# Dummy arithmetic on all four engines at the start of an attention and expert block, three filler products ahead of the second pair's keys, and reordered queues

## The chip, the cores and the metric

One Trainium2 chip, all 8 cores. Each core computes one image of the batch of 8, with its own launch of the same program and nothing exchanged between cores. The metric is the device time of the slowest core in microseconds.

Four engines work on data: TensorE (PE; its weight loads are shown apart as PEld), VectorE (DVE), ScalarE (ACT) and GpSimd (POOL). SyncE (SP) issues most transfers.

## The reference

The input `x` is 8 images of 256 channels and 32 x 32 places (1024 tokens). Per image:

```
x = x + attention(layernorm_over_channels(x))       # eps 1e-6
    Q = elu(wq x + bq) + 1;  K = elu(wk x + bk) + 1;  V = (wv x + bv) / L     (8 heads of 32)
    KV = K^T V;  Z = 1 / (Q . sum(K) + 1e-6);  out = wo (Q KV Z) L + bo
t = tokens(x);  n = layernorm(t)                     # eps 1e-5
    g = softmax(n W_gate + b_gate) - 0.25 * sigmoid(n W_thr + b_thr)
    w = max(g, 0) / sum(max(g, 0))
x = t + sum over 8 experts of w_e * (n W_exp[e] + b_exp[e])
```

## The kernel before

The 1024 tokens are 8 tiles of 128; two tiles make a pair, so there are 4 pairs. Every engine has its own queue, written out by hand as a list of calls at the end of its block; an engine does its list strictly in order and waits at semaphores (`wait_ge`). There is no planner: the order of the list is the schedule.

Stage 1, keys and queries (the first third of the span). SyncE loads the key weights, the images of the four pairs (`x_in`, channels on partitions) and the token form (`x_tok`), then the other weights. TensorE multiplies nine dummy products (`warm_up`), of which the last seven use a tile of varied numbers, `varied`, written by GpSimd's iota. Then it projects the keys of the pairs, with the two products that spread biases over the partitions (`spread_biases`, `p_bkq` and `p_bog`) in between, sums keys times tokens (`add_keys`), projects queries, and forms the 256 x 256 state (`sum_keys`, `form_kv`, `form_mix`). VectorE takes token statistics (`input_stats`) and applies bias and the elu map. GpSimd turns variance into a scale (`scale_input`), and adds the output bias to the tokens (`add_bias`). ScalarE normalises tokens into `n1` (`normalise`), takes exponentials, and copies the key sums out of PSUM (`products_out`, tile `xk`).

The expert weights are used as two parts of reduced precision. ScalarE writes the high part (`experts_high(n)`, tile `we_hi`, for n = 0 to 7), and then VectorE (n = 0, 2, 4) or GpSimd (the others) the low part (`experts_low(n)`, tile `we_lo`).

Stage 2 (from about 33 us) is a loop over the 8 tiles on each engine (`step(s)`). TensorE holds the products of gate and experts, 24 to 28 records of 128 x 512 a tile.

The transition is what the change touches most. TensorE's list there is: `add_keys(3)`, `sum_keys`, `form_kv`, `project_queries(2, 1)`, `form_mix`, `project_queries`, `turn_queries(0)`, `project_queries(3, 1)`, `attend(0)`, `project_queries`, `turn_tokens(0)`, `attend(1)`, `gate(0)`, and then the steps. `turn_tokens(0)` (L1048) waits for `x2`, which VectorE's `residual(0)` (L743) writes. `residual(0)` waits for `attend(0)` and for `mean1`, which `input_means` (L659) writes from ScalarE's `output_bias` (L463). VectorE's list there is: `experts_low(0)`, `queries_map(1)`, `experts_low(2)`, `experts_low(4)` (L645), `dot_queries(0)` (L701), `mask_kv`, `denominator_sums(0)`, `invert_denominators(0)`, `scale_queries(0)` (L726, tile `qz`), `denominator_sums(1)`, `queries_in(2)`, `invert_denominators(1)`, `mix_low` (L749), `residual(0)`. GpSimd's is: `experts_low(1)`, `experts_low(3)`, `dot_queries(1)`, `experts_low(5)`, `(6)`, `(7)` (all L338). ScalarE's is: `experts_high(0..2)`, `queries_exp(1)`, `experts_high(3)`, `(4)`, `output_weight_means`, `products_out` (L505), `output_weights`, `key_sums_out` (L500), `experts_high(5)`, `mix_out`, `experts_high(6)`.

Of the kernel before, what the change touches and what calls it, by code (L numbers as in the profile page):

```python
# [12 lines left out]
P = 128  # L13
# [19 lines left out]
EXPERT_BANKS = 3  # L33
WARM_UP = 9
FLAT = 2
B_COLS = 3 * C + E + 1
B_ROW = P - 1
GATE_OPS = 8
# [28 lines left out]
def build(nc, x_cm, x_tm, wk, wq, wv, wv_last, wo, b_rows, w_gated, b_exp, out):  # L67
    ctx = ExitStack()
    with ctx:
        def sb(name, shape, dt=F32):  # L70
            return ctx.enter_context(nc.sbuf_tensor(name, shape, dt))
# [4 lines left out]
        def sem(name):  # L76
            return ctx.enter_context(nc.semaphore(name))

        def f32(ap):
            return ap.bitcast(F32)  # L80

        ident = sb("ident", [P, P])
        ones = sb("ones", [P, P])
        varied = sb("varied", [P, P], mybir.dt.int32)
        mask = sb("mask", [P, K2, P])
        zeros = sb("zeros", [P, E])
        neg_one = sb("neg_one", [P, 1])
# [113 lines left out]
        tm_loaded = [sem(f"tm_loaded{p}") for p in range(PAIRS)]  # L201
        y_stored = sem("y_stored")
        const_set, ones_set, pad_set = sem("const_set"), sem("ones_set"), sem("pad_set")
        varied_set = sem("varied_set")
        w_pair_set, w_mean_done, w_set_in = sem("w_pair_set"), sem("w_mean_done"), sem("w_set_in")
        wo_mean, wo_set, bo_mean_set = sem("wo_mean"), sem("wo_set"), sem("bo_mean_set")
        bias_spread, bias_set = sem("bias_spread"), sem("bias_set")
# [1 line left out]
        we_lo_dve, we_lo_gp = sem("we_lo_dve"), sem("we_lo_gp")  # L209
        sums1_set, stats1_set, var1_set, rstd1_set = sem("sums1_set"), sem("stats1_set"), sem("var1_set"), sem("rstd1_set")  # L210
        shift1_set, mean1_set, n1_set, x_res_set = sem("shift1_set"), sem("mean1_set"), sem("n1_set"), sem("x_res_set")
        k_projected, k_t_set, k_exp_set, k_set = sem("k_projected"), sem("k_t_set"), sem("k_exp_set"), sem("k_set")
        centre_out, k_centred = sem("centre_out"), sem("k_centred")
        keys_added = sem("keys_added")
# [20 lines left out]

        def flat(ap):
            return ap.rearrange("p k l -> p (k l)")

        def heads(ap):
            return ap.rearrange("p t (h d) -> p (t h) d", h=HEADS)  # L240
# [46 lines left out]
        def _(gp):  # L287
# [24 lines left out]
            def scale_input(p):  # L312
                gp.wait_ge(stats1_set, 2 * p + 2)
                gp.tensor_scalar(var1[:, pair(p)], stats1[:, pair(p), 1], EPS_LN1, 1.0, ALU.add, ALU.mult).then_inc(var1_set, 1)  # L314
                gp.wait_ge(var1_set, p + 1)
                gp.tensor_tensor(rstd1[:, pair(p)], var1[:, pair(p)], neg_half[:, 0:2], ALU.pow).then_inc(rstd1_set, 1)  # L316
                gp.wait_ge(rstd1_set, p + 1)
                for t in (2 * p, 2 * p + 1):
                    gp.tensor_scalar(shift1[:, t:t + 1], stats1[:, t, 0:1], rstd1[:, t:t + 1], -1.0,  # L319
                                     ALU.mult, ALU.mult).then_inc(shift1_set, 1)  # L320

            def value_weights():
                gp.wait_ge(ld_wv, 16)
# [4 lines left out]
            def add_bias(p):  # L328
                if p == 0:
                    gp.wait_ge(bias_set, 2)  # L330
                gp.wait_ge(tm_loaded[p], 16)
                gp.tensor_tensor(x_res[:, pair(p)], x_tok[:, pair(p)], b_o.unsqueeze(1).to_broadcast([P, 2, C]),  # L332
                                 ALU.add).then_inc(x_res_set, 1)
# [61 lines left out]
            def step(s):  # L395
# [18 lines left out]
                if s < TILES - 1:  # L414
                    add_pair(s)

            scale_input(0)
            scale_input(1)
            add_bias(0)
            scale_input(2)  # L420
            scale_input(3)
            add_bias(1)
            value_weights()
            experts_low(1)
            experts_low(3)
# [12 lines left out]
        def _(act):  # L438
# [127 lines left out]
            def step(s):  # L566
                if s > 0:
                    weights_out(s - 1)
                    scale_seventh(s - 1)
                if 0 < s < TILES - 1:  # L570
                    gate_exp(s)
                if real(s + 1):
                    tokens_high(s + 1)
                if s % 2 == 0 and real(s + 2):
                    queries_out(s // 2 + 1)
                if s < TILES - 1:
                    scale_pair(s)
                if s > 0:
                    bias_out(s - 1)
                if s == TILES - 2:  # L580
                    gate_exp(s + 1)
                if real(s + 2):
                    token_power(s + 2)
                if s == TILES - 1:
                    weights_out(s)

            key_centres()
            projection_biases()
            normalise(0)
            keys_exp(0)  # L590
            other_biases()
            normalise(1)
            output_bias()
            keys_exp(1)
            biases_high()
            normalise(2)
            keys_exp(2)
            normalise(3)
            keys_exp(3)
            queries_exp(0)  # L600
            experts_high(0)
            experts_high(1)
            experts_high(2)
            queries_exp(1)
            experts_high(3)
            experts_high(4)
            output_weight_means()
            products_out()
            output_weights()
            key_sums_out()  # L610
            experts_high(5)
            mix_out()
            experts_high(6)
# [13 lines left out]
        def _(dve):  # L627
# [224 lines left out]
            def last_step_of_all():  # L852
# [18 lines left out]
                add_last(6, p_sixth, 4)  # L871
                add_last(7, expert_columns(t, 7), 5, to=y[:, t])

            dve.memset(cen_n[:, :], -1.0 / C).then_inc(ones_set, 1)
            dve.memset(ones[:, :], 1.0).then_inc(ones_set, 1)
            weight_pairs(0)
            weights_in(0)
            input_stats(0)
# [7 lines left out]
            keys_out(1)  # L886
            input_stats(3)
            keys_map(1)
            input_means()
            keys_out(2)  # L890
            keys_out(3)
            queries_in(0)
# [4 lines left out]
            experts_low(0)  # L897
            queries_map(1)
            experts_low(2)
            experts_low(4)  # L900
            dot_queries(0)
            mask_kv()
            denominator_sums(0)
            invert_denominators(0)
            scale_queries(0)
            denominator_sums(1)
            queries_in(2)
            invert_denominators(1)
            mix_low()
            residual(0)  # L910
            tokens_low(0)
            residual(1)
# [9 lines left out]
        def _(pe):  # L922
# [11 lines left out]
            def warm_up(n):  # L934
                all_ones = nc.const_aps.tensor(1.0, [P, P], F32)
                for _ in range(FLAT):
                    pe.matmul(p_kv[:, 0:P], all_ones, all_ones, start=True, stop=True)  # L937
                pe.wait_ge(varied_set, 1)
                for _ in range(n - FLAT):
                    pe.matmul(p_kv[:, 0:P], f32(varied[:, :]), f32(varied[:, :]), start=True, stop=True)  # L940

            def spread_biases(to, at):
                pe.wait_ge(ones_set, 2)
# [33 lines left out]
            def add_keys(p):  # L977
                if p == 0:
                    pe.wait_ge(const_set, ROW_CONSTS)
                pe.wait_ge(n1_set, 2 * p + 2)  # L980
                pe.wait_ge(k_set, p + 1)
                for c in (1, 0):
                    for t in (2 * p, 2 * p + 1):
                        last = pe.matmul(xk_banks[c][:, 0:C], n1[:, t, half(c)], k_o[:, t], start=t == 0, stop=t == TILES - 1)  # L984
                    if p == PAIRS - 1:
                        last.then_inc(keys_added, 1)
# [172 lines left out]
            weight_means(0)  # L1159
            project_first_keys(1)  # L1160
            spread_biases(p_bkq, slice(0, 2 * C))
            project_keys(1)
            spread_biases(p_bog, slice(2 * C, B_COLS))
            project_keys(2)
            project_keys(3, 1)
            weight_means(1)
# [79 lines left out]
```

## Time and profile before

| | us |
|---|---|
| runs | 94.06, 93.84, 94.18 (median 94.06) |
| profiled execution, its own time | 94.02 |
| its span, core 6 (slowest), first to last instruction | 92.2 |
| spans of cores 0 to 7 | 91.4, 91.6, 91.7, 92.2, 91.6, 91.7, 92.2, 92.0 |
| mean granted TensorE clock of the cores | 0.994 to 1.000 |

Busy time on core 6: TensorE 87.6 us, its weight loads 75.6, VectorE 70.9, GpSimd 59.0, ScalarE 45.1. Transfers fill the first 22 us and are rare afterwards. A row of the timeline has its start in us from the span's start, its length, the engine and line, the operation with output and inputs, the shape and the count of instructions that it joins; in brackets stands the idle time before it and what ended it.

### The profile page before, as it was taken

How to read it: one execution, taken by the hardware profiler on the slowest of the kernel's cores; microseconds unless marked ns; L12 is line 12 of the kernel's file. 1: busy time of each engine (PE TensorE's matmuls, PEld its weight loads, DVE VectorE, ACT ScalarE, POOL GpSimd, SP SyncE). 2: the span in 40 equal slices, each digit the busy share in tenths (PEclk: the TensorE clock that was granted, in tenths of full speed). 3: DMA queues.
4: the chain of work that ended last, by engine and by line, in shares of the span. 5: the costliest groups of instructions: out<-in, count | busy, mean ns of one | idle time of the engine just before them, and what ended most of it. 6: DMA issues, size and time to landing. Idle time of an engine off the chain costs nothing.

```text
span 92.2 us, 1718 instructions; the slowest of 8 cores (91.4 to 92.2 us)
## 1 busy us (share of the span) xinstructions
PE 87.6 (95%) x474; PEld 75.6 (82%) x474; DVE 70.9 (77%) x230; ACT 45.1 (49%) x133; POOL 59.0 (64%) x122
## 2 busy tenths in 40 slices
PE   6999999999979999999999999999999999999960
PEld 6977878888768778898888889889889789788850
DVE  1107399999998869989798889785886775888880
ACT  0002975999977866540745172265184264372200
POOL 6701529896827989730569999699928638649600
PEclk9999999999999999999999999999999999999998
DMA  2979999993000000000000100101000101001011
GB/s 31 294 165 305 313 282 241 296 329 125 0 4 14 0 0 0 0 0 7 0 0 0 57 0 0 57 4 64 0 0 16 41 0 56 0 0 64 0 60 57
DMA packets 4235, 6.64 MB, mean 72 GB/s; under 512 B 417, under 2 KB 1665, under 8 KB 4226
## 3 DMA queue, kind: packets, MB, share of 16 engines
q1 hardware_dynamic: 4224, 6.53, 23.8%
q8 instruction: 4, 0.07, 0.3%
q14 instruction: 5, 0.04, 0.2%
q10 hardware_dynamic: 2, 0.00, 0.0%
HBM read 5.49 MB, written 1.05 MB: 71 GB/s over the span
## 4 chain that ended last, share of the span: by engine, by line
PE 76%; ACT 8%; DVE 6%; POOL 4%; issue 2%; DVEq 0%; POOLq 0%
PE bank L925 61%; PE bank L940 3%; ACT we_hi L473 3%; ACT n L484 2%; DVE acc_last L858 2%; PE bank L1048 2%; PE bank L1021 2%; POOL rstd L316 2%; POOL x_res L332 1%; PE bank L937 1%; ACT k_e L491 1%; POOL shift L319 1%; PE bank L1115 1%; PE bank L997 1%; DVE bank L677 1%
## 5 line engine op out<-in xcount | busy, mean ns | idle before, releaser
L925 PE MATMUL bank<-we_hi,n_hi 128*128 128x512 f32 (+2 forms) x82 | 22.7, 358 | 0.0
L925 PE MATMUL bank<-we_hi,n_lo 128*128 128x512 f32 (+2 forms) x82 | 21.7, 346 | 0.0
L925 PE MATMUL bank<-we_lo,n_hi 128*128 128x512 f32 (+2 forms) x82 | 21.7, 345 | 0.0
L925 PEld LDWEIGHTS bank<-we_hi,n_lo 128*128 128x128 f32 x82 | 14.1, 188 | 2.2 <-DVE n_lo L759 0.2
L925 PEld LDWEIGHTS bank<-we_lo,n_hi 128*128 128x128 f32 x82 | 14.2, 188 | 2.0
L806 DVE SCALAR_TENSOR_TENSOR acc<-bank,w_scale,acc 128x256 f32<-128x256 f32 x28 | 13.5, 481 | 0.8 <-PE bank L925 0.3
L925 PEld LDWEIGHTS bank<-we_hi,n_hi 128*128 128x128 f32 x82 | 13.2, 189 | 1.0
L526 ACT ACTIVATE square<-x 128x256 f32<-128x256 f32 x8 | 3.3, 418 | 12.8 <-DVE x L743 12.8
L388 POOL TENSOR_TENSOR triple<-bias_sum,x_in 128x256 f32<-128x256 f32 x7 | 5.2, 738 | 5.2 <-ACT x_in L564 5.1
L338 POOL TENSOR_TENSOR we_lo<-we_raw,we_hi 128x512 fp32r<-128x512 f32 (+1 forms) x5 | 7.2, 1438 | 1.3 <-ACT we_hi L473 1.2
L531 ACT ACTIVATE n_hi<-bank 128x256 fp32r<-128x256 f32 x8 | 3.1, 384 | 9.6 <-PE bank L1048 9.4
L925 PE MATMUL bank<-q_w,x_in 128*128 128x256 f32 x32 | 7.7, 379 | 0.0
L984 PE MATMUL bank<-k_o,n 128*128 128x256 f32 x32 | 7.2, 379 | 0.0
L984 PEld LDWEIGHTS bank<-k_o,n 128*128 128x128 f32 x32 | 6.1, 190 | 0.8
L925 PEld LDWEIGHTS bank<-q_w,x_in 128*128 128x128 f32 x32 | 5.9, 190 | 0.7
L376 POOL TENSOR_TENSOR pair_sum<-x_in 128x256 f32<-128x256 f32 x7 | 5.2, 736 | 1.2 <-ACT x_in L547 1.2
L393 POOL TENSOR_TENSOR y<-acc,triple 128x256 f32<-128x256 f32 x7 | 5.2, 736 | 1.0
L925 PE MATMUL bank<-k_w,x_in 128*128 128x256 f32 x24 | 5.7, 379 | 0.0
L314 POOL TENSOR_SCALAR var<-stats 128x2 f32<-128x2 f32 x4 | 0.8, 212 | 7.3 <-DVE stats L654 7.2
L479 ACT ACT_TABLE_LOAD x1 | 1.3, 1283 | 8.7 <-DVE stats L654 8.7
L925 PEld LDWEIGHTS bank<-k_w,x_in 128*128 128x128 f32 x24 | 4.6, 190 | 1.1 <-issue 0.4
L345 POOL TENSOR_TENSOR q_dot<-q_o,k_sum 128x512 f32<-128x512 f32 x3 | 3.8, 1281 | 2.5 <-ACT k_sum L500 2.3
(137 smaller groups left out, 201.2 us busy)
## 6 DMA issues: line engine op xcount, KB each, us to landing
we_raw<-in_w_gated SPq DMA_DIRECT2D x3, 512.0 KB, 11.7
x_in<-in_x_cm SPq DMA_DIRECT2D x4, 256.0 KB, 6.3
x_tok<-in_x_tm SPq DMA_DIRECT2D x4, 256.0 KB, 7.2
out_x<-y SPq DMA_DIRECT2D x8, 128.0 KB, 1.9
we_raw<-in_w_gated SPq DMA_DIRECT2D x1, 522.0 KB, 9.2
wkq_t<-in_wk SPq DMA_DIRECT2D x1, 256.0 KB, 2.7
wkq_t<-in_wq SPq DMA_DIRECT2D x1, 256.0 KB, 7.7
wv_t<-in_wv SPq DMA_DIRECT2D x1, 256.0 KB, 7.7
```

The costliest lines, as they stand in the source:

```text
L338: gp.tensor_tensor(we_lo[:, k, cols], we_raw[:, k, cols], f32(we_hi[:, k, cols]), ALU.subtract).then_inc(we_lo_gp, 1)
L345: gp.tensor_tensor(q_dot[:, p % 2], q_o[:, pair(p)], k_sum[:, :].unsqueeze(1).to_broadcast([P, 2, C]), ALU.mult).then_inc(q_dot_gp, 1)
L376: gp.tensor_tensor(pair_sum[:, :], scaled[:, t % 2, 0], scaled[:, t % 2, 1], ALU.add).then_inc(pair_set, 1)
L388: gp.tensor_tensor(triple[:, :], bias_sum[:, :], b_term[:, t % 2], ALU.add).then_inc(triple_set, 1)
L393: gp.tensor_tensor(y[:, t], acc[:, t % 2], triple[:, :], ALU.add).then_inc(y_set, 1)
L473: act.activation(we_hi[:, k, padded(GROUPS[g])], we_raw[:, k, padded(GROUPS[g])], ACT.Copy).then_inc(we_hi_set, 1)
L526: act.activation(square[:, :], x2[:, i], ACT.Square, accum_out=power[:, i:i + 1]).then_inc(power_set, 1)
L531: act.activation(flat(n2_hi[:, t % 2]), p_tn[:, 0:C], ACT.Copy).then_inc(n2_hi_set, 1)
L806: dve.scalar_tensor_tensor(acc[:, i], psum, w_scale[:, i, e:e + 1], acc[:, i] if base is None else base, ALU.mult, ALU.add).then_inc(acc_s ...
L925: m = pe.matmul(to, a, b, start=first and n == 0, stop=last and n == len(terms) - 1)
L940: pe.matmul(p_kv[:, 0:P], f32(varied[:, :]), f32(varied[:, :]), start=True, stop=True)
L984: last = pe.matmul(xk_banks[c][:, 0:C], n1[:, t, half(c)], k_o[:, t], start=t == 0, stop=t == TILES - 1)
```

## The change

A new 128 x 128 tile `noise` is made on VectorE from `varied`: (varied - 1.5) x 4, so numbers of both signs up to about 2. TensorE's warm-up uses it in place of `varied`. VectorE, ScalarE and GpSimd each do dummy work on it, read four times over as 128 x 512, into tiles that nothing reads: three products on VectorE, six squares on ScalarE, two products on GpSimd, each engine waiting for the one before. TensorE does three more such products (128 columns) ahead of `project_keys(1)`, into a bank that `project_keys(1)` then overwrites.

In the queues: the second bias product, `add_bias(0)` and `(1)`, and `other_biases` move up; `normalise(3)` goes from ScalarE to GpSimd; `output_bias`, `biases_high` and `experts_high(4)` move down on ScalarE, `experts_high(3)` up by one; on VectorE `experts_low(4)` and `input_means` move down.

```diff
+FILL = 3
+IDLE_DVE, IDLE_ACT, IDLE_GP = 3, 6, 2
...
+        def spread_noise():
+            return noise[:, :].unsqueeze(1).to_broadcast([P, 4, P])
...
+            def normalise(p):
+                gp.wait_ge(shift1_set, 2 * p + 2)
+                for t in (2 * p, 2 * p + 1):
+                    gp.tensor_scalar(n1[:, t, 0:C - 1], x_tok[:, t, 0:C - 1], rstd1[:, t:t + 1], shift1[:, t:t + 1],
+                                     ALU.mult, ALU.add).then_inc(n1_gp, 1)
...
+            gp.wait_ge(noise_set, 1)
+            for n in range(IDLE_GP):
+                need(gp, idle_gp_done, n)
+                gp.tensor_tensor(idle_gp[:, :, :], spread_noise(), spread_noise(), ALU.mult).then_inc(idle_gp_done, 1)
             scale_input(0)
+            add_bias(0)
             scale_input(1)
-            add_bias(0)
+            add_bias(1)
             scale_input(2)
             scale_input(3)
-            add_bias(1)
+            normalise(3)
             value_weights()
...
+                if s == 0:
+                    biases_high()
...
+            act.wait_ge(noise_set, 1)
+            for n in range(IDLE_ACT):
+                need(act, idle_act_done, n)
+                act.activation(idle_act[:, :, :], spread_noise(), ACT.Square).then_inc(idle_act_done, 1)
             key_centres()
             projection_biases()
+            other_biases()
             normalise(0)
             keys_exp(0)
-            other_biases()
             normalise(1)
-            output_bias()
             keys_exp(1)
-            biases_high()
             normalise(2)
             keys_exp(2)
-            normalise(3)
             keys_exp(3)
             queries_exp(0)
             experts_high(0)
             experts_high(1)
             experts_high(2)
+            experts_high(3)
             queries_exp(1)
-            experts_high(3)
-            experts_high(4)
             output_weight_means()
             products_out()
             output_weights()
             key_sums_out()
+            experts_high(4)
+            output_bias()
             experts_high(5)
...
+            dve.wait_ge(varied_set, 1)
+            dve.tensor_scalar(noise[:, :], f32(varied[:, :]), -1.5, 4.0, ALU.add, ALU.mult).then_inc(noise_set, 1)
             dve.memset(cen_n[:, :], -1.0 / C).then_inc(ones_set, 1)
             dve.memset(ones[:, :], 1.0).then_inc(ones_set, 1)
+            dve.wait_ge(noise_set, 1)
+            for n in range(IDLE_DVE):
+                need(dve, idle_dve_done, n)
+                dve.tensor_tensor(idle_dve[:, :, :], spread_noise(), spread_noise(), ALU.mult).then_inc(idle_dve_done, 1)
             weight_pairs(0)
...
             keys_map(1)
-            input_means()
             keys_out(2)
...
             experts_low(2)
-            experts_low(4)
             dot_queries(0)
             mask_kv()
             denominator_sums(0)
             invert_denominators(0)
             scale_queries(0)
+            experts_low(4)
             denominator_sums(1)
             queries_in(2)
             invert_denominators(1)
             mix_low()
+            input_means()
             residual(0)
...
-                pe.wait_ge(varied_set, 1)
+                pe.wait_ge(noise_set, 1)
                 for _ in range(n - FLAT):
-                    pe.matmul(p_kv[:, 0:P], f32(varied[:, :]), f32(varied[:, :]), start=True, stop=True)
+                    pe.matmul(p_kv[:, 0:P], noise[:, :], noise[:, :], start=True, stop=True)
+
+            def fill(to, n):
+                for _ in range(n):
+                    pe.matmul(to, noise[:, :], noise[:, :], start=True, stop=True)
...
-                pe.wait_ge(n1_set, 2 * p + 2)
+                if p == PAIRS - 1:
+                    pe.wait_ge(n1_gp, 2)
+                else:
+                    pe.wait_ge(n1_set, 2 * p + 2)
...
             spread_biases(p_bkq, slice(0, 2 * C))
+            spread_biases(p_bog, slice(2 * C, B_COLS))
+            fill(k_banks[1][:, 0:P], FILL)
             project_keys(1)
-            spread_biases(p_bog, slice(2 * C, B_COLS))
             project_keys(2)
```

## Rows read from the trace of the kernel before

**Rows 1.** The page: its first line, busy times, GpSimd's slices, the chain by engine.

```profile
span 92.2 us, 1718 instructions; the slowest of 8 cores (91.4 to 92.2 us)
PE 87.6 (95%) x474; PEld 75.6 (82%) x474; DVE 70.9 (77%) x230; ACT 45.1 (49%) x133; POOL 59.0 (64%) x122
...
POOL 6701529896827989730569999699928638649600
...
PE 76%; ACT 8%; DVE 6%; POOL 4%; issue 2%; DVEq 0%; POOLq 0%
```

**Rows 2.** Timeline of TensorE on core 6, from the second bias to the keys.

```profile
10.34 0.61 PE L946 MATMUL bank<-b_pad,ones 128*128 128x265 f32 x2
10.79 2.75 PE L925 MATMUL bank<-k_w,x_in 128*128 128x256 f32 x12
13.59 0.67 PE L953 MATMUL bank<-w_pair,cen_n 128*128 128x256 f32 x2
14.10 1.03 PE L925 MATMUL bank<-k_w,x_in 128*128 128x256 f32 x4
...
20.14 5.34 PE L984 MATMUL bank<-k_o,n 128*128 128x256 f32 x24
```

**Rows 3.** Timeline of TensorE on core 6, sum of keys to the first turn.

```profile
26.17 0.70 PE L990 MATMUL bank<-xk,last_row 128*128 128x256 f32 x2 [0.69 <-ACT xk L505]
26.71 1.05 PE L997 MATMUL bank<-xk,wv_t 128*128 128x128 f32 x8
27.60 1.03 PE L925 MATMUL bank<-q_w,x_in 128*128 128x256 f32 x4
...
33.42 0.20 PEld L1048 LDWEIGHTS bank<-ident,x 128*128 128x128 f32 x2 [0.33 <-DVE w_row L745]
```

**Rows 4.** Timeline of ScalarE on core 6.

```profile
8.68 1.28 ACT L479 ACT_TABLE_LOAD   x1 [8.68 <-DVE stats L654]
...
15.97 0.40 ACT L463 ACTIVATE bo_copy<-b_og 128x256 f32<-128x256 f32 x1
...
16.43 0.69 ACT L491 ACTIVATE k_e<-bank,neg_one 128x512 f32<-128x512 f32 x1
...
19.52 1.09 ACT L484 ACTIVATE n<-x_tok,shift,rstd 128x255 f32<-128x255 f32 x2
...
27.98 0.62 ACT L473 ACTIVATE we_hi<-we_raw 128x512 fp32r<-128x512 f32 x1
```

**Rows 5.** Timeline of VectorE and GpSimd on core 6, 27 to 33 us.

```profile
26.98 0.69 DVE L701 TENSOR_TENSOR q_dot<-q_o,bank 128x512 f32<-128x512 f32 x1
...
29.36 0.69 DVE L726 TENSOR_TENSOR qz<-q_o,z 128x512 f32<-128x512 f32 x1
29.39 1.80 POOL L338 TENSOR_TENSOR we_lo<-we_raw,we_hi 128x512 fp32r<-128x512 f32 x1
...
31.14 1.27 POOL L338 TENSOR_TENSOR we_lo<-we_raw,we_hi 128x512 fp32r<-128x512 f32 x1
...
31.99 0.98 DVE L749 TENSOR_TENSOR mix_lo<-mix,mix_hi 128x516 fp32r<-128x516 f32 x1 [0.20 <-ACT mix_hi L520]
...
32.89 0.47 DVE L743 SCALAR_TENSOR_TENSOR x<-bank,mean,x_res 128x256 f32<-128x256 f32 x1
```

**Rows 6.** The same timeline, the low parts ahead of it.

```profile
24.61 1.27 POOL L338 TENSOR_TENSOR we_lo<-we_raw,we_hi 128x512 fp32r<-128x512 f32 x1 [0.42 <-ACT we_hi L473]
...
25.27 1.17 DVE L645 TENSOR_TENSOR we_lo<-we_raw,we_hi 128x512 fp32r<-128x512 f32 x1
...
26.36 0.68 DVE L645 TENSOR_TENSOR we_lo<-we_raw,we_hi 128x512 fp32r<-128x512 f32 x1
```

**Rows 7.** First key products of core 0, of core 6, and VectorE's means.

```profile
4.73 1.11 PE L925 MATMUL bank<-wkq_t,x_in 128*128 128x256 f32 x4
...
4.81 1.82 PE L925 MATMUL bank<-wkq_t,x_in 128*128 128x256 f32 x4
...
17.76 0.22 DVE L659 TENSOR_SCALAR mean<-stats,bo_mean 128x8 f32<-128x8 f32 x1
```

More of the change, by code:

```diff
@@ L84, in build @@
         varied = sb("varied", [P, P], mybir.dt.int32)
+        noise = sb("noise", [P, P])
+        idle_dve, idle_act, idle_gp = (sb(n, [P, 4, P]) for n in ("idle_dve", "idle_act", "idle_gp"))
         mask = sb("mask", [P, K2, P])
@@ L203, in build @@
         const_set, ones_set, pad_set = sem("const_set"), sem("ones_set"), sem("pad_set")
-        varied_set = sem("varied_set")
+        varied_set, noise_set = sem("varied_set"), sem("noise_set")
+        idle_dve_done, idle_act_done, idle_gp_done = sem("idle_dve_done"), sem("idle_act_done"), sem("idle_gp_done")
         w_pair_set, w_mean_done, w_set_in = sem("w_pair_set"), sem("w_mean_done"), sem("w_set_in")
@@ L211, in build @@
         shift1_set, mean1_set, n1_set, x_res_set = sem("shift1_set"), sem("mean1_set"), sem("n1_set"), sem("x_res_set")
+        n1_gp = sem("n1_gp")
         k_projected, k_t_set, k_exp_set, k_set = sem("k_projected"), sem("k_t_set"), sem("k_exp_set"), sem("k_set")
```

## Prediction

> **What bounds the kernel now.** I read the page's busy shares and its chain first. TensorE is busy 87.6 of 92.2 us and holds 76% of the chain that ended last [rows 1]. The end moves only if TensorE gets more work, loses some, or waits. The profiled execution took 94.02 us, so 1.8 us lie around the span of its slowest core; the median of 94.06 is the same within 0.05%. I work on core 6, the slowest, and count in changes to its time.
>
> Second, the order of time on TensorE. A row's length holds the drain of its last product, so the pace comes from starts. Eight records of 128 columns (four f32 products) run from 26.71 to the next row's 27.60, 0.111 each, though the row says 1.05 [rows 3]. The same 0.16 off the 2.75 us of 12 records of 256 columns gives 2.59, 0.215 each [rows 2]. Now the gaps can be found. Twelve records from 10.79 end at 13.38 and the next starts at 13.59: a gap of 0.21; two more end at 14.02, the next starts at 14.10: 0.08 [rows 2]. Twenty-four records from 20.14 end at 25.31, but the sum of keys starts at 26.17: a gap of 0.86, ended by the xk copy of ScalarE [rows 2, 3]. Behind it there is little: 0.33 on the weight path ahead of the first turn of tokens at 33.42 [rows 3].
>
> Third, who ends them. At 0.86 it is ScalarE, whose rows follow each other closely from 15.97 on [rows 4]. The start at 33.42 hangs on residual(0), which VectorE starts at 32.89, straight behind mix_lo; its one pause is 0.20 us ahead of mix_lo [rows 5]. So there are two narrow places, one behind the other: ScalarE up to the xk copy, then VectorE up to residual(0).
>
> **The change, part by part.**
> Dummy work at the start. VectorE gets noise and three products of 128x512, at 0.69 each (qz, the same size) 2.1 us. Its first useful result, w_pair, is read behind the first four product records, not before 6.4 [rows 5, 7]: more than 2 us of cover. ScalarE: the table load of 1.28, now in front of k_centre, moves ahead of six squares at 0.69 (k_e, the same size); 1.3 + 4.1 from about 1.4 end at 6.8, and its first useful step waits for stats until 8.68 [rows 4]. GpSimd: two products of 1.27 (we_lo, the same size) in the slices in which it has nothing to do, 4.6 to 6.9 and beyond; its first useful step waits for the same stats [rows 1, 4, 5]. All three cost nothing. If the cover of one were gone, it would cost its overshoot. The nine warm-up products keep their count and columns.
>
> Three fills ahead of project_keys(1): six records of 0.111, +0.66 on TensorE. The bog bias product (0.45, from 10.34 to 10.79) changes places with project_keys(1) [rows 2]: nothing. Project_keys(1) now starts at 10.34 - 8 x 0.215 = 8.62, and would at 9.7. A core that waits for its image there hides part of the fills; core 6 doesn't.
>
> The gaps of 0.29 at 13.4. ScalarE loses the table load from the path, so VectorE's centre, keys_out(0) and second w_pair come up to 1.28 earlier while TensorE comes later: both gaps go, -0.29.
>
> The gap of 0.86. ScalarE sheds ahead of xk: the table load 1.28, output_bias 0.46 (15.97 to 16.43), normalise(3) 1.0 (it goes to GpSimd, which then has three us to spare before add_keys(3) reads it), biases_high and experts_high(4), some 0.6 each [rows 4]. TensorE reaches the end of the keys at 25.31 + 0.66 - 0.29 = 25.68. The first half of the sums is copied while the second half is made, so sum_keys starts at once: -0.86. Sum so far: 0.66 - 0.29 - 0.86 = **-0.49**. On GpSimd add_bias(0) and (1) each move one place ahead, between two scale_inputs that wait for VectorE's stats: nothing. Biases_high comes back in step 0, on an engine that is busy 49% of the span [rows 1]: nothing, and 1.2 us (two copies of 0.6) of late expert_biases(0) at most if that cover is gone.
>
> What is late next. experts_low(4) leaves the place ahead of dot_queries(0), where it takes 0.62 from start to start, and goes between scale_queries(0) and denominator_sums(1). Leaving gives little: q_dot starts at 26.98 and its input ends at 26.17 + 0.70 = 26.87 [rows 3, 5, 6]. input_means (0.22) goes behind mix_lo, 0.2 with the wait for its own result less the overlap [rows 7]. Both are now in front of residual(0). Queued behind them on VectorE are queries_in(2), the second inversion, mix_lo and residual(0); turn_tokens(0) waits for that, and in TensorE's order attend(1), gate(0) and everything else stand behind it. VectorE can give back only its pause of 0.20. Where nothing blocks anything: -0.49 + 0.62 - 0.20 + 0.20 = +0.13.
>
> Blocking between VectorE and GpSimd. we_lo of 512 columns takes 0.68 on VectorE when GpSimd is quiet, and 1.17 when it isn't. Then VectorE's ends 0.56 behind GpSimd's: 24.61 + 1.27 = 25.88 against 26.44, and for mix_lo 31.14 + 1.27 = 32.41 against 32.97 [rows 5, 6]. The other way round, GpSimd's at 29.39 takes 1.80 in place of 1.27, since qz was running: it went on at 31.19 - 1.27 = 29.92, that is 0.13 ahead of the end of qz's record [rows 5]. One has it, the other stands. The Trainium skill has this as a rule (SBUF — State Buffer, Who interferes with whom): a VectorE instruction with two SBUF inputs and a GpSimd instruction that reads SBUF exclude each other, and whoever issues first keeps the shared ports to its end. The trace agrees, by the numbers just given.
>
> Now the new place. Shifted by -0.49, qz ends at 29.56 and lets go at 29.43. GpSimd's experts_low(5) waits for ScalarE: the place behind k_sum, 27.98 now [rows 4], comes at 27.42 (q_dot 0.56 earlier); experts_high(4) takes 0.57 there, output_bias 0.46, and experts_high(5) ends at 28.45 + 0.62 = 29.07. So GpSimd stands at the door from 29.15 on when qz lets go, and experts_low(4) comes behind it. It ends at 29.43 + 1.27 + 0.56 = 31.26, 1.70 behind qz's end where denominator_sums(1) used to follow at once: what stands behind is 1.70 - 0.49 = 1.2 later than now. mix_lo could then start at 31.99 - 0.20 + 1.21 = 33.0. GpSimd's next two run from 31.12 to 32.39 and to 33.66, so mix_lo ends at 33.66 + 0.56 = 34.22, 1.25 later than now; with input_means +1.45. **94.02 + 1.45 = 95.5.**
>
> **The rivals.**
> VectorE goes first: experts_low(4) follows qz without letting GpSimd in and ends at 30.2. GpSimd's three then end near 31.3, 32.5 and 33.8, mix_lo at 32.5 + 0.56 = 33.07, +0.10; with input_means +0.30: 94.3. For it: records of VectorE overlap, the next starts 0.08 ahead of the last one's end (32.97 and 32.89). Against it: GpSimd has waited 0.28 us by then, and went on 0.13 ahead of the end of qz last time [rows 5].
> Neither blocks: +0.13, and 0.3 less for a mix_lo of 0.68: 93.9. It needs GpSimd to come later than 29.5; the sum above has it 0.28 early.
> The gain stands whole: -0.49, 93.5. It needs 0.8 us of slack on VectorE ahead of residual(0); the rows show 0.20.
> The clock rises earlier. The four product records at 4.81 take core 6 1.82 us, where core 0 takes 1.11 and the later pace is 0.86 [rows 7], while the page prints a granted clock of full speed from the start. Core 6 came to the higher of the two levels 0.7 later. If the new work raised it sooner, the slowest core would win up to 0.7; on top of VectorE first, 93.6. Against it: TensorE gets no column more in that stretch.
> The xk copy isn't freed. If another link holds ScalarE, the fills cost 0.66 - 0.29 with no return: 95.1 to 96.
>
> **How the numbers follow.** GpSimd first, 95.5: 0.42. VectorE first, 94.3: 0.25. Neither blocks, 93.9: 0.12. The gain stands or the clock rises earlier, 93.5 to 93.7: 0.18. The xk copy isn't freed: 0.03. What a measurement can tell from no change is about 0.3%, 0.28 us: 93.8 to 94.3. Slower takes the first, the last and 0.11 of the second: 0.56. Faster is the fourth, 0.18. The same is the rest, 0.26. The range goes from 93.7, which leaves out most of the fourth, to 95.8, the first with 0.3 for one more wait at the door.
>
> **What would show it.** Fills: six more records ahead of project_keys(1), which starts near 9.7 on a core like 6. Second: no gap ahead of the sum of keys. Third: a new wait of TensorE ahead of the first turn of tokens, released by VectorE's x. From the start of the sum of keys to that turn it is 33.42 - 26.17 = 7.25 us now; it would be 9.2 if GpSimd went first, 8.0 if VectorE did. The record of experts_low(4) on VectorE would be 1.7 to 1.9 us or 0.68. I am wrong if that record and mix_lo's are both short, or if the turn comes less than 7.5 us behind the sum of keys.

## The result and the profile after

| | before | after |
|---|---|---|
| median of 6 runs each, us | 94.12 | 97.73 |
| lowest run, us | 93.84 | 96.85 |
| ratio after to before, 95% interval | | 1.033 [1.026, 1.040] |
| profiled execution, us | 94.02 | 97.15 |
| its slowest core and span, us | core 6, 92.2 | core 2, 95.2 |

The change makes the kernel 3.3% slower. The prediction was 95.5 with a range up to 95.8: the sign is right, the size is not, and the time lies outside the range. (In two of the six runs of the changed kernel, and in some runs of most versions below, a pair of cores or more stays at a lower granted clock, near 0.83 on average, and the program takes 105 to 107 us; the ratios leave such runs out, and where few others are left I read the cores at full clock.)

The page after, the lines that answer to those of [rows 1], with TensorE's slices and its granted clock:

```profile
span 95.2 us, 1742 instructions; the slowest of 8 cores (93.4 to 95.2 us)
PE 89.7 (94%) x480; PEld 77.4 (81%) x480; DVE 74.7 (78%) x234; ACT 47.9 (50%) x137; POOL 62.9 (66%) x126
...
PE   6999999999999929999999999999999999999980
...
PEclk9999999999999996599999999999999999999998
...
PE 87%; DVE 8%; issue 1%; DVEq 0%
```

Two slices stand out and they are neighbours. TensorE has one slice at 2 (a slice is 2.4 us long), and straight behind it its granted clock is 6 and 5 in place of 9. ScalarE, 8% of the chain before, is gone from it.

TensorE's timeline on core 2, the parts that answer to [rows 2] and [rows 3]:

```profile
9.04 0.83 PE L974 MATMUL bank<-noise 128*128 128x128 f32 x6
9.71 4.48 PE L955 MATMUL bank<-k_w,x_in 128*128 128x256 f32 x20
14.02 0.59 PE L987 MATMUL bank<-w_pair,cen_n 128*128 128x256 f32 x2
14.46 1.03 PE L955 MATMUL bank<-k_w,x_in 128*128 128x256 f32 x4
15.32 1.89 PE L1021 MATMUL bank<-k_o,n 128*128 128x256 f32 x8
...
20.50 5.34 PE L1021 MATMUL bank<-k_o,n 128*128 128x256 f32 x24
25.68 0.59 PE L1027 MATMUL bank<-xk,last_row 128*128 128x256 f32 x2
...
32.18 1.02 PE L955 MATMUL bank<-q_w,x_in 128*128 128x256 f32 x4
35.21 0.44 PE L1085 MATMUL bank<-ident,x 128*128 128x128 f32 x2 [2.01 <-DVE w_row L769]
```

The fills cost what six records cost (9.04 to 9.71), the gaps at 13.4 are closed, and the gap of 0.86 ahead of the sum of keys is gone: 24 records of 0.215 from 20.50 end at 25.66. In its place TensorE waits 2.01 us for VectorE ahead of the first turn of tokens. Sum of keys to turn: 9.53 us, 7.25 before.

VectorE and GpSimd in that stretch (their timelines on core 2), answering to [rows 5]:

```profile
28.94 0.86 DVE L750 TENSOR_TENSOR qz<-q_o,z 128x512 f32<-128x512 f32 x1
29.72 1.76 DVE L669 TENSOR_TENSOR we_lo<-we_raw,we_hi 128x512 fp32r<-128x512 f32 x1
...
33.15 1.25 DVE L773 TENSOR_TENSOR mix_lo<-mix,mix_hi 128x516 fp32r<-128x516 f32 x1
34.32 0.22 DVE L683 TENSOR_SCALAR mean<-stats,bo_mean 128x8 f32<-128x8 f32 x1
34.67 0.48 DVE L767 SCALAR_TENSOR_TENSOR x<-bank,mean,x_res 128x256 f32<-128x256 f32 x1
```

```profile
27.97 1.28 POOL L360 TENSOR_TENSOR q_dot<-q_o,k_sum 128x512 f32<-128x512 f32 x1 [3.13 <-ACT k_sum L520]
29.41 4.44 POOL L353 TENSOR_TENSOR we_lo<-we_raw,we_hi 128x512 fp32r<-128x512 f32 x3 [0.15 <-ACT we_hi L493]
```

GpSimd starts its first of three low parts at 29.41, while qz holds the inputs; experts_low(4) comes behind it and takes 1.76 us. That is the case forecast as the likeliest. VectorE has no pause left between 28.94 and the means.

What was not forecast is what follows the wait. The stretch from 36 to 40 us, on core 2 and then on core 3 (columns: length, busy time and records of PE, PEld, DVE, ACT, POOL, then the granted clock, the DMA share and its GB/s):

```profile
36.00:40.00 4.00, 4.00 (x15) 3.37 (x14) 3.62 (x16) 2.29 (x8) 3.38 (x5) 0.58 0.00 0
```

```profile
36.00:40.00 4.00, 4.00 (x23) 3.36 (x22) 3.63 (x16) 2.29 (x8) 3.38 (x5) 1.00 0.00 0
```

Both cores run the same products; core 3 has 23 of them in those 4 us, core 2 only 15. On cores 0, 2, 4 and 5 the records of the granted clock have it at half, the lower of its two levels (1.2 GHz), for 3.41 us, starting between 35.3 and 36.6 us. What TensorE did before that: dense products, the wait of 2.0 us, and 0.8 to 1.4 us of products. Cores 1, 3, 6 and 7 keep the higher level. The rest of the program, from the turn to the end, takes 59.9 to 60.1 us on the four and 58.4 to 58.7 on the others: the lower clock costs a core 1.5 us. The spans show it:

```profile
core 2: 95.2 us, clock 0.979
core 3: 93.6 us, clock 1.000
core 4: 94.6 us, clock 0.982
core 5: 94.9 us, clock 0.977
core 6: 94.2 us, clock 1.000
```

### The profile page after: what moved, and what is told of

It reads as the page before. It is cut to its first block, busy times and chain, and to the rows that moved or that the text cites. A ratio compares the mean times of both kernels' runs of the same rounds, so it can differ in the third digit from the quotient of the medians.

```text
span 95.2 us, 1742 instructions; the slowest of 8 cores (93.4 to 95.2 us)
## 1 busy us (share of the span) xinstructions
PE 89.7 (94%) x480; PEld 77.4 (81%) x480; DVE 74.7 (78%) x234; ACT 47.9 (50%) x137; POOL 62.9 (66%) x126
## 4 chain that ended last, share of the span: by engine, by line
PE 87%; DVE 8%; issue 1%; DVEq 0%
PE bank L955 66%; PE bank L1021 7%; PE bank L970 3%; PE bank L1085 2%; DVE we_lo L669 2%; PE bank L1058 1%; PE bank L980 1%; DVE mix_lo L773 1%; DVE bank L739 1%; PE bank L967 1%; PE bank L1152 1%; PE bank L987 1%; DVE qz L750 1%; DVE bank L713 1%; PE bank L1140 1%
## 5 line engine op out<-in xcount | busy, mean ns | idle before, releaser
L955 PE MATMUL bank<-we_hi,n_lo 128*128 128x512 f32 (+2 forms) x82 | 22.3, 355 | 0.0
L955 PE MATMUL bank<-we_lo,n_hi 128*128 128x512 f32 (+2 forms) x82 | 22.3, 354 | 0.0
L955 PEld LDWEIGHTS bank<-we_hi,n_lo 128*128 128x128 f32 x82 | 14.6, 195 | 2.3 <-DVE n_lo L783 0.2
L374 POOL TENSOR_SCALAR var<-power 128x1 f32<-128x1 f32 x8 | 1.6, 200 | 6.1 <-ACT square L546 5.6
L783 DVE TENSOR_TENSOR n_lo<-bank,n_hi 128x256 fp32r<-128x256 f32 x8 | 3.4, 420 | 2.5 <-ACT n_hi L551 2.3
L397 POOL TENSOR_TENSOR bias_sum<-pair_sum,x_in 128x256 f32<-128x256 f32 x7 | 5.2, 740 | 0.0
```

Source lines behind the costliest of these rows:

```text
L397: gp.tensor_tensor(bias_sum[:, :], pair_sum[:, :], scaled7[:, t % 2], ALU.add).then_inc(bias_sum_set, 1)
L783: dve.tensor_tensor(flat(n2_lo[:, t % 2]), p_tn[:, 0:C], f32(flat(n2_hi[:, t % 2])), ALU.subtract).then_inc(n2_lo_set, 1)
L955: m = pe.matmul(to, a, b, start=first and n == 0, stop=last and n == len(terms) - 1)
```

## The experiments

Theory 1: VectorE's list ahead of residual(0) is too long (experts_low(4) behind GpSimd, then input_means), TensorE waits 2 us, and that wait lets the clock fall. The rivals: the dummy work or the fills cost the time themselves; the new queues of ScalarE and GpSimd do; the low clock in the records costs nothing. "d" below is the time from the sum of keys to the first turn of tokens, "rest" that from the turn to the end. The comments in the edits are added here; they say where a call stands.

**Both moves undone.** a1_both_back is the changed kernel with four calls back in their old places:

```diff
@@ ScalarE @@
+            output_bias()            # behind normalise(1)
+            experts_high(4)          # behind queries_exp(1)
-            experts_high(4)
-            output_bias()            # both ahead of experts_high(5)
@@ VectorE @@
+            input_means()            # behind keys_map(1)
+            experts_low(4)           # behind experts_low(2)
-            experts_low(4)           # behind scale_queries(0)
-            input_means()            # ahead of residual(0)
```

> The changed kernel with experts_high(4), experts_low(4), output_bias and input_means at their places of before; dummy work, fills and all other moves stay. Theory 1 (VectorE's queue ahead of residual(0), and the clock falls because of the wait that it makes): the wait of 2.0 us ahead of the first turn of tokens goes, from the sum of keys to that turn 7.2 to 7.4 us again, no core shows the lower clock level in the middle, 93.6 to 94.2. Theory 2 (the dummy work or the fills lower the clock later on): the wait goes, but some cores still show 3.4 us at the lower level near 36 us, 95.0 to 95.6. Theory 3 (another move, such as normalise(3) on GpSimd, makes TensorE wait): the wait stays near 2 us, 97.

Measured: 93.5 us in its one undisturbed run. In the profiled run d is 7.14 to 7.15 on the four cores at full clock, rest 58.5 to 58.6, no lower level between 30 and 40 us. The turn follows the products ahead of it without a pause (TensorE's timeline, core 2):

```profile
32.25 1.02 PE L955 MATMUL bank<-q_w,x_in 128*128 128x256 f32 x4
33.21 0.44 PE L1085 MATMUL bank<-ident,x 128*128 128x128 f32 x2
```

So all of the loss, and more, sits in these four calls. Dummy work, fills and the other queues stand in this kernel and it is no slower than before.

**One of the two undone.** a2_low4_back puts back experts_high(4) and experts_low(4) alone.

> The changed kernel with only experts_high(4) and experts_low(4) back at their places; input_means stays ahead of residual(0). Theory 1: all but 0.2 of the delay was experts_low(4) and its blocking; sum of keys to turn 7.4 to 7.7 us, no lower clock in the middle, 93.9 to 94.5. Theory 2: as far, but with the lower clock on some cores, 95.3 to 95.9. Theory 3: the wait stays, 97.

Measured: 95.18 us, d 8.52, spans of 93.1 to 93.3 on six cores. The expectation of d missed by 0.8 to 1.1. The timeline of VectorE and GpSimd, core 1, says why:

```profile
29.35 4.71 POOL L353 TENSOR_TENSOR we_lo<-we_raw,we_hi 128x512 fp32r<-128x512 f32 x3
...
31.95 0.98 DVE L773 TENSOR_TENSOR mix_lo<-mix,mix_hi 128x516 fp32r<-128x516 f32 x1 [0.20 <-ACT mix_hi L540]
32.85 1.23 DVE L683 TENSOR_SCALAR mean<-stats,bo_mean 128x8 f32<-128x8 f32 x1
```

The means are 8 columns, 0.22 us when GpSimd is quiet. Behind mix_lo they are up against GpSimd's last low part, which ends at 34.06, and take 1.23, to 34.08. In the changed kernel this doesn't show (0.22 at 34.32), since experts_low(4) has made VectorE so late that GpSimd has finished. Each move alone is dear; together they overlap.

**experts_low(4) alone, in the kernel before.** a3_low4_alone:

```diff
@@ VectorE @@
-            experts_low(4)           # behind experts_low(2)
+            experts_low(4)           # behind scale_queries(0)
```

> The kernel before with one edit: experts_low(4) behind scale_queries(0) on VectorE. Theory 1: its record is 1.7 to 1.9 us long and ends 0.55 behind GpSimd's we_lo, TensorE waits 1.2 to 1.5 us ahead of the first turn of tokens, 95.2 to 95.5 if the clock holds, up to 96.8 if a wait of that length lets it fall on one core. Theory 2 (the dummy work lowers the clock): 95.2 to 95.5, all cores at the full clock in the middle.

Measured: ratio 1.0165 [1.007, 1.026], d 8.92. Its record on core 1:

```profile
30.64 1.77 DVE L645 TENSOR_TENSOR we_lo<-we_raw,we_hi 128x512 fp32r<-128x512 f32 x1
```

Here GpSimd's low part is in front again, in the old queues and without dummy work. TensorE waits 1.6 us and no core's clock falls.

**Both VectorE moves, in the kernel before.** c2_vector_moves is a3_low4_alone with input_means moved ahead of residual(0) too; output_bias stays early.

> The kernel before with both moves on VectorE's queue (experts_low(4) behind scale_queries(0), input_means behind mix_low) and nothing else: no dummy work, no fills. Theory 1 (the length of TensorE's wait decides on the clock, whatever caused it): wait of 1.8 to 2.0 us ahead of the first turn, sum of keys to turn 9.1 to 9.3 us, and on some cores 3.4 us at the lower level behind it, 96.2 to 97.2. Theory 2 (the dummy work takes part in lowering the clock): the same wait, all cores at the full clock in the middle, 95.8 to 96.1.

Measured: ratio 1.0313 [1.024, 1.039], d 10.13 where 9.1 to 9.3 was expected. No clock fell, and yet it costs as much as the whole change, because here even qz is caught behind GpSimd:

```profile
30.74 2.96 POOL L338 TENSOR_TENSOR we_lo<-we_raw,we_hi 128x512 fp32r<-128x512 f32 x2
30.88 1.69 DVE L726 TENSOR_TENSOR qz<-q_o,z 128x512 f32<-128x512 f32 x1
...
32.49 1.76 DVE L645 TENSOR_TENSOR we_lo<-we_raw,we_hi 128x512 fp32r<-128x512 f32 x1
...
32.62 0.65 PE L1021 MATMUL bank<-ident,qz 128*128 128x128 f32 x4 [0.90 <-DVE qz L726]
```

Core 0, the one profiled, starts its sum of keys at 27.52, 1.3 to 2.1 us later than the others; d, the same on all eight, is free of that. The wait is split here, 0.90 ahead of the turn of queries and 1.69 ahead of the turn of tokens, with products between.

**VectorE let in first.** b4_dve_first makes GpSimd wait for experts_low(4) ahead of its experts_low(5):

```diff
@@ GpSimd @@
             dot_queries(1)
+            gp.wait_ge(we_lo_dve, 3)
             experts_low(5)
```

> The changed kernel with one wait more: GpSimd starts experts_low(5) only when VectorE has finished experts_low(4). If the blocking is what makes experts_low(4) long: its record falls from 1.76 to 0.68 us, denominator_sums(1) and queries_in(2) come 1.1 earlier, mix_lo is then blocked in turn by GpSimd's next one (1.0 to 1.5 us long), and sum of keys to turn falls from 9.53 to 8.2 to 8.9 us; a wait of TensorE under 1.4 us, full clock on all cores. If the record is long for another reason (the width, the waits): it stays above 1.5 us and the turn stays at 9.5.

Measured: ratio 1.0314 [1.024, 1.039], d 9.68 where 8.2 to 8.9 was expected. VectorE's, GpSimd's and TensorE's records on core 3:

```profile
29.63 0.68 DVE L670 TENSOR_TENSOR we_lo<-we_raw,we_hi 128x512 fp32r<-128x512 f32 x1
...
30.39 4.19 POOL L353 TENSOR_TENSOR we_lo<-we_raw,we_hi 128x512 fp32r<-128x512 f32 x3 [1.23 <-DVE we_lo L670]
...
31.97 1.48 DVE L774 TENSOR_TENSOR mix_lo<-mix,mix_hi 128x516 fp32r<-128x516 f32 x1
...
33.38 1.23 DVE L684 TENSOR_SCALAR mean<-stats,bo_mean 128x8 f32<-128x8 f32 x1
...
35.28 0.44 PE L1086 MATMUL bank<-ident,x 128*128 128x128 f32 x2 [2.17 <-DVE w_row L770]
```

Two things follow. The 1.76 is GpSimd's doing: with GpSimd held, the same record takes 0.68. And it buys nothing, because GpSimd's three low parts then fall on mix_lo (1.48) and on the means (1.23). With a wait of 2.17 us the clock falls on seven of eight cores in the profiled run.

**The wait filled.** a4_wait_filled puts eight dummy products (16 records of 128 columns) into the changed kernel, ahead of turn_tokens(0), where TensorE has nothing else to do:

```diff
@@ TensorE @@
             project_queries(3, 1, 1)
+            pe.wait_ge(q_set, 1)
+            fill(q_banks[0][:, 0:P], 8)
             turn_tokens(0)
```

> The changed kernel with eight more dummy products of 128 columns (1.8 us) on TensorE in the place of its wait, right ahead of turn_tokens(0). The end of the wait is set by VectorE as before. Theory 1 (the wait lets the clock fall): the turn comes at the same time, 9.5 us behind the sum of keys, but all cores keep the full clock; 95.6 to 96.0. Theory 2 (dummy work lowers the clock): as the changed kernel or worse, 97 or more, with 3.4 us at the lower level near 36 us.

Measured: on the cores at full clock (six in the profiled run) d is 9.52 to 9.55 as without the filling, rest 58.4 to 58.6, and no lower level between 30 and 40 us. No comparable time of the whole program came out of its six runs, so the same was done in a calmer kernel, below.

**The moves without dummy work.** c3_moves_no_dummy is the changed kernel with its new queues, but without dummy work, noise and fills (the warm-up reads `varied` again).

```diff
-IDLE_DVE, IDLE_ACT, IDLE_GP = 3, 6, 2
+IDLE_DVE, IDLE_ACT, IDLE_GP = 0, 0, 0
@@ TensorE @@
-            fill(k_banks[1][:, 0:P], FILL)
```

> The changed kernel with all its moves, but without any dummy work: no noise, no products or squares on the other three engines, no fills, warm-up on varied. The wait ahead of the first turn of tokens should be as in the changed kernel or 0.1 to 0.5 us longer (the fills no longer delay TensorE). Theory 1 (the length of TensorE's wait decides on the clock): in every run some cores show 3.4 us at the lower level behind the wait, mean clock 0.977 to 0.982 on them, 96.3 to 97.3. Theory 2 (without the dummy work the clock holds): all cores at full clock in the middle, 95.2 to 95.8.

Measured: 96.56 us, ratio 1.0213 [1.015, 1.028]; d 9.35, a wait of 2.00, and the clock falls for 3.41 us on cores 2 and 7 of the profiled run. The wait on core 2:

```profile
34.72 0.44 PE L1071 MATMUL bank<-ident,x 128*128 128x128 f32 x2 [2.00 <-DVE w_row L761]
```

So the fall comes with the moved steps, not with the dummy work.

**The same with the wait filled.** e1_moves_filled8 is c3_moves_no_dummy with the eight products in the wait (on `varied`); e2_moves_filled3 has three.

> All moved steps, no dummy work and no fills, plus eight dummy products (16 records of 128 columns, 1.8 us) in TensorE's wait ahead of turn_tokens(0); the wait's end is set by VectorE, so the products themselves cost nothing. Theory 1 (the wait lowers the clock, and the lower clock costs 1.4 us on the slowest core): no stretch at the lower level between 30 and 40 us on any core, sum of keys to turn of tokens 9.35 as without the filling, spans 92.5 to 93.7, time 95.1 to 95.6, ratio to before 1.010 to 1.015 (1.021 without the filling). Theory 2 (the records of the granted clock in that stretch cost nothing in time, the loss is elsewhere): the time stays at 96.5, ratio 1.02 to 1.025.

> The same with three dummy products (6 records of 128 columns, 0.66 us) at the head of the wait, so that 1.3 us of it are left. Theory 1 as the waits of the runs so far have it (1.3 to 1.7 us keep the clock, 2.0 don't): no lower level between 30 and 40 us, time 95.1 to 95.6, the same as with eight. Rival (any wait ahead of this turn lowers the clock unless it is filled whole): some cores at the lower level for 3.41 us, the slowest core 1.4 longer, time 96.5.

The spans, first without filling, then with eight products, and below them TensorE's timeline on core 2 with the eight products in the wait:

```profile
core 1: 92.9 us, clock 0.997
core 2: 94.8 us, clock 0.978
...
core 7: 93.9 us, clock 0.978
```

```profile
core 2: 92.5 us, clock 1.000
...
core 6: 93.3 us, clock 1.000
core 7: 92.6 us, clock 1.000
```

```profile
31.73 1.95 PE L1208 MATMUL bank<-varied 128*128 128x128 f32 x16
33.90 0.44 PE L1071 MATMUL bank<-ident,x 128*128 128x128 f32 x2 [0.23 <-DVE w_row L761]
```

Measured for e1_moves_filled8: 95.34 us, ratio 1.0131 [1.009, 1.017]. Undisturbed runs lie between 95.11 and 95.66 against 95.83 and 96.63 without the filling, with the same d (9.34 to 9.37). The two groups of runs don't overlap. The gain is 1.2 us by the medians (96.56, 95.34) and 0.8 by the two ratios, whose intervals overlap a little, so its size is less sure than its sign (the two kernels ran at different times, each beside the kernel before). The dummy products change nothing else that the rows show, and no core of a profiled run with them falls; the cores that fell without them have a rest of 60.1 in place of 58.5 to 58.8. So the lower clock is the cause of that part of the loss. With three products (TensorE's timeline, core 0) a wait of 1.35 us is left:

```profile
34.24 0.44 PE L1071 MATMUL bank<-ident,x 128*128 128x128 f32 x2 [1.35 <-DVE w_row L761]
```

On the cores at full clock nothing falls to the lower level between 30 and 40 us, and the one comparable run took 95.51 us; a single time, so it points the same way and settles nothing.

**What the start is worth.** Five kernels without the four costly calls, or without any moves.

b1_dummy_alone: the kernel before, its queues untouched, with the dummy work and noise, no fills. b3_queues_only: a1_both_back without fills, dummy work and noise. b2_back_no_fill: a1_both_back without the fills alone.

> The kernel before with only the dummy work on VectorE, ScalarE and GpSimd and the warm-up on noise; queues as before, no fills. My account: noise is ready 0.15 us later than varied, so the first key products start at 5.1 at the earliest in place of 4.95; the table load leaves ScalarE's path, but the sum of keys is set by ScalarE's later queue; sum of keys to turn 7.2 us; 93.9 to 94.4. Rival: the dummy work raises the clock sooner or later than before, which would show as a shift of the moment at which product records of 256 columns fall to 0.215 us, outside the 4.5 to 6.3 us of before: 93.4 or 95.

> The changed kernel without dummy work, without fills, warm-up on varied, and with experts_high(4), experts_low(4), output_bias and input_means at their places of before. What is left are the moves of other_biases, add_bias, biases_high, normalise(3), experts_high(3) and the second bias product. By my sum this is the half of the change that gains: the xk copy comes earlier, the gap of 0.86 us ahead of the sum of keys shrinks or goes, from there on all as before (7.15 to 7.25 us to the turn): 93.0 to 93.7. If the table load, back on ScalarE's path, holds the xk copy, 93.7 to 94.1.

> The changed kernel with the four steps back at their places (a1_both_back) and without the three fills; dummy work stays. The price of the fills: I put 0.66 us on TensorE where project_keys(1) doesn't wait for its image. On cores at the same moment of the clock's rise the sum of keys should come 0.3 to 0.66 earlier than in a1_both_back; 92.9 to 93.3 where all cores keep the full clock. If ScalarE or VectorE set the sum of keys there, the fills were free and it comes at the same time.

Measured: 0.9947 [0.991, 0.998], 0.9955 [0.992, 0.999] and 0.9861 [0.981, 0.992]. Each half is worth 0.5%. The undisturbed runs of b1_dummy_alone lie at 93.2 to 93.7 but for one of 94.57, below the 93.9 to 94.4 that was expected. The dummy work's half needed a reason, since the result doesn't use it. Its first act on ScalarE is the table load, at 1.26 us in place of 8.68 [rows 4]. d2_table_alone tests that: the kernel before and one square of one column; c4_queues_table is the same on b3_queues_only.

```diff
@@ ScalarE @@
+            act.wait_ge(varied_set, 1)
+            act.activation(early[:, :], f32(varied[:, 0:1]), ACT.Square).then_inc(early_set, 1)
             key_centres()
```

> The kernel before with that one square at the head of ScalarE's list and nothing else. If the 0.5% that the dummy work alone gained came from the table load leaving the path: the gap ahead of the sum of keys falls from 0.86 us to 0.1 to 0.3, 93.3 to 93.7, ratio 0.991 to 0.997. If it came from the dummy work (an earlier rise of the clock, for one): 94.1, the gap as before.

> The kernel with the gaining moves only (the one called b3_queues_only), plus one square of one column at the head of ScalarE's list, so that the table load of 1.28 us lies at 1.3 us and not in front of k_centre. If the gain of the dummy work alone was the table load: the sum of keys comes another 0.3 to 0.8 us earlier on cores that don't wait for their image, 92.8 to 93.4. If it was the dummy work itself: no difference to 93.8 (its median of undisturbed runs).

ScalarE's timeline of d2_table_alone, core 4:

```profile
1.26 1.28 ACT L589 ACT_TABLE_LOAD   x1 [1.26 <-PEq L1207]
2.56 0.20 ACT L589 ACTIVATE early<-varied 128x1 f32<-128x1 f32 x1
8.84 0.84 ACT L480 ACTIVATE k_centre<-bank,stats 128x256 f32<-128x256 f32 x2 [6.08 <-DVE stats L657]
```

Measured: 0.992 [0.989, 0.995] for the square alone, as much as for all the dummy work. The Trainium skill (ScalarE: Activation LUTs, What ACT_TABLE_LOAD costs) gives some 1283 ns for the load itself, and these rows agree with 1.28 us. c4_queues_table is 93.12 us, 0.9897 [0.986, 0.994], and beats both kernels. b2_back_no_fill had 92.92 and 92.76 us in its two undisturbed runs, too few to set it apart.

The price of the fills follows from the mean start of the sum of keys over the eight cores of a profiled run: 25.83 us before, 25.03 in b2_back_no_fill, 24.81 in c4_queues_table, 25.62 after. By these means closing the gaps gives 1.0, the noise and dummy work take back 0.2, the fills 0.6. They are rough: among the cores of one run the start differs by up to 1.3 us (24.93 to 26.23 after), and the kernels compared differ in more than the one thing. The fills are the best founded: a1_both_back and b2_back_no_fill differ in them alone, and there the first of project_keys(1)'s products comes at 9.66 and 9.06 on the mean of eight cores, 0.6 apart.

## Why the prediction was wrong

On the slowest cores, 6 before and 2 after, the spans differ by 3.00 us, in three parts that can be read off: the sum of keys starts 0.49 earlier (26.17, 25.68), d is 2.28 longer, the rest is 1.21 longer (58.81, 60.02). With 0.13 around the span that is the 3.13 between the two profiled executions. The prediction had -0.49, +1.94 and nothing.

- **Dummy work is free: nearly.** noise, to which I gave no time of its own on TensorE's path, takes 0.74 us beside GpSimd's memset, and it lets TensorE's varied warm-up products start at 1.90 in place of 1.75. That 0.15 fits the rough 0.2 above. The three products, six squares and two GpSimd products cost nothing where they stand: VectorE's w_pair starts at 4.35 on its transfer, ScalarE's k_centre at 8.66 and GpSimd's var at 8.79 on stats.
- **Fills +0.66, gaps -1.15: right in kind.** 0.6 and -1.0 as means over cores. The -0.49 to the hundredth on core 2 is luck of the core; over all eight the sum of keys is 0.21 earlier.
- **The gap of 0.86 goes: right**, and by the mechanism named. xk's second copy starts at 25.88 while the products of the first half run.
- **GpSimd first: right.** 1.7 to 1.9 was given for experts_low(4), 1.76 came on every core. d was 0.34 longer than forecast. Of that 0.18 is mix_lo, which ended at 34.40 instead of 34.22, since qz too was held by dot_queries(1) (0.86 in place of 0.69), and 0.16 is the means, which lengthened the stretch from mix_lo's end to the turn by 0.36 (0.81, 0.45 before) in place of 0.20.
- **The step that failed is "94.02 + 1.45 = 95.5".** It let the delay ahead of the turn of tokens end at the turn, as if everything behind it kept its pace. The list of rivals asked of the clock only whether it would rise earlier at the start. The wait of 2.0 us opened a fall of the granted clock to 1.2 GHz for 3.41 us, 1.5 us on a core and 1.2 more on the slowest. With 0.34 for d and 0.13 around the span this is the whole miss: 1.21 + 0.34 + 0.13 = 1.68, and 97.15 - 95.47 is 1.68 (95.5 is 95.47 rounded). Without the clock the time would have been 95.9, just past the range's end of 95.8.
- **The VectorE-first rival (94.3) was not a way out.** b4_dve_first ran it: experts_low(4) takes 0.68 as it said, but it priced the means at 0.20 and mix_lo at an end of 33.07. Measured, mix_lo takes 1.48 and the means 1.23, and the time is 97.1 to 97.6. The rivals at 93.5 to 93.9 needed a short record or slack on VectorE; neither is there. The clock at the start rose no earlier: the first four product records take 1.50 us on core 2 and 1.82 on core 6 before, but on the mean of eight cores 1.44 against 1.36, and on seven of them they start at 5.04 or later, where 4.73 was the earliest before. The 0.3 between the two slowest cores is chance of the core.
- **The range** reached 0.3 above the likeliest case, for one more wait at the door. The longer d (0.34) used that up, and nothing was left for the clock, which had no price.

What stays open: why four cores keep the clock over the same 2.0 us wait and four don't. Waits of 1.3 to 1.7 us (a2_low4_back, a3_low4_alone, c2_vector_moves) lowered no core's clock in the profiled runs; 2.0 and 2.2 lowered some in every one. The same followed a wait of another kind. Core 6 of d2_table_alone got its image late, and after 2.17 us its clock, at the higher level for the first four products, went to the lower for 3.41 us (1.91 for four records that took 1.10 just before):

```profile
6.99 1.10 PE L928 MATMUL bank<-wkq_t,x_in 128*128 128x256 f32 x4 [2.17 <-DMA x_in<-in_x_cm]
7.92 1.01 PE L956 MATMUL bank<-w_pair,cen_n 128*128 128x256 f32 x2
8.72 1.91 PE L928 MATMUL bank<-wkq_t,x_in 128*128 128x256 f32 x4
```

No run here says what sets the border.

## What to carry to other kernels

A delay on the path doesn't end where the wait ends: if TensorE stands still long enough in dense work, price the clock behind the wait too, and where the work can't be moved, dummy products inside the wait can win that part back, as in e1_moves_filled8. Before a VectorE step is moved, lay GpSimd's list beside the new place: a step of 0.2 us can cost 1.2 there, and settling who goes first only moves the block to the next step. When dummy work seems to pay, look for the one useful thing it triggers; here a single one-column activation did as much as eleven dummy operations and the noise.

## What the runs showed of the hardware

- A wait of 2.0 us inside dense work was followed in the changed kernel and in c3_moves_no_dummy, on some cores, by 3.41 us at the lower TensorE clock, which costs 1.5 us; in e1_moves_filled8 sixteen records of dummy products in that wait, 1.95 us long, kept the higher clock on all eight cores.
- A VectorE tensor_scalar of 8 columns waits for a GpSimd tensor_tensor as a large instruction does: 1.23 us in place of 0.22, in a2_low4_back and b4_dve_first alike. The Trainium skill (SBUF — State Buffer, Who interferes with whom) counts tensor_scalar among the operations that can take the shared ports, when their operands meet a mode's conditions; the 1.23 agrees that this one contends, and no run here shows in which mode it went.
- Of two back-to-back VectorE steps the second doesn't keep the inputs from a GpSimd instruction that already waits: 1.75 to 1.78 us for experts_low(4) on every core of all seven versions that place it behind qz with GpSimd free (the changed kernel and a3, a4, c2, c3, e1, e2), 0.68 in b4_dve_first, where a semaphore holds GpSimd.
